# A two-layer decoder on one core: the fourth tile's attended batches added up by TensorE with the identity, and two feed-forward blocks put behind its projection

## The chip, the cores and the metric

The kernel runs on one core of a Trainium2 chip. The metric is the device time of one execution in microseconds (us), and less is better. The times are medians over several executions. The profile is one execution of its own, recorded by the hardware profiler.

## The reference

The reference is a decoder of two layers over 8 sequences of 56 tokens with 256 features each, and a context of 1500 rows per sequence. Each layer is a self-attention, a cross-attention over the context and a feed-forward part, each added to the stream `x`. Cut to the part that the change touches:

```python
x = x + _L0_attn_ref(_layernorm(x), ...)
x = x + _L0_xattn_ref(_layernorm(x), ctx_2048, mask, ...)
x = x + _L0_ffn_ref(_layernorm(x), ...)          # quantised, with a Hadamard transform
x = x + _L1_attn_ref(_layernorm(x), L1_attn_weight_qkv, L1_attn_weight_proj)
x = x + _L1_xattn_ref(_layernorm(x), ctx_2048, ...)   # adds one summary row per sequence, normalised
x = x + _L1_ffn_ref(_layernorm(x), L1_ffn_W1, L1_ffn_W2)

def _L1_ffn_ref(x, W1, W2):
    h = einsum('bsf', x, W1)           # 256 -> 1024
    a = gelu(clip(round(h / 0.1)) * 0.1)
    return einsum('bsd', a, W2)        # 1024 -> 256
```

The self-attention of the second layer (`_L1_attn_ref`) runs across the batch: a token attends to the tokens at the same position in its own and in earlier sequences. It has 16 heads of 16 features with 4 key/value heads. For a token of the last tile that is a weighted sum of up to 8 value rows of 256 numbers (after the key/value heads are repeated), followed by a 256x256 projection.

## The kernel before

The 448 tokens are four tiles of 112 (two sequences each), numbered 0 to 3. `TT` is 112, `D` is 256, `P` is 128, `DC` is 2 (halves of the features), `FC` is 8 (blocks of the 1024 hidden features). Each engine has its own program, written out by hand, and runs it strictly in that order. The engines meet through counting semaphores: `pe.wait_ge(s_acc, 4)` holds TensorE's queue until `s_acc` has reached 4.

A long loop over the context makes up most of the time. Inside it, the chain of the second layer is worked off for tiles 0 to 2, twelve steps behind each other. Tile 3 is the last, and the loop is over when its chain runs, so its steps stand at the end of each engine's program. The change is there, in the last 25 us.

The steps of that end, in the order of the chain of tile 3:

- VectorE multiplies the softmax weights `p1` with the values `kv1` for all 8 batches at once into `prod` (112 rows of 8 x 256 numbers, `attend`, L1115). `prod` is a part of the buffer `wraw`, so the profile calls it `wraw`.
- VectorE halves it three times: 1024 + 1024 numbers (`halve`, L1123), 512 + 512 (L1127), and 256 + 256 into `acc` (`gather`, L1130; the profile calls it `xn`), which counts `s_acc` up to 4.
- TensorE turns `acc` (`turn_attended(3)`, L1655: two transposes of 112 x 128 into `T0`), ScalarE copies the result out of PSUM (`move_aT`, L585), and TensorE projects it (`project_attended(3)`, L1661).
- VectorE adds the projection to the stream (`add_proj(3)`, L1134), and a row of normalisations follows on VectorE and GpSimd (`add_summary`, `scale_summary`, `add_normalised`, `normalise7`, L1156). Two `last_add` calls (L1165) of tiles 0 and 1 stand in between, each of which waits for the second feed-forward layer of its tile (`s_fo`).
- TensorE turns the normalised rows (`turn_x7(3)`, L1667), ScalarE copies them (L589), and the feed-forward part of tile 3 follows in four quarters (L1868, L725, L1319, L730, L1875), then the last addition and the output.

TensorE also works off the second feed-forward layer of tiles 0 to 2 here. `hidden_part(t, half)` (L1775) is half of that layer for a tile: four matmuls that contract 128 hidden features each, giving 112 x 256. There are six such parts. `keep_warm(n)` (L1724) are n matmuls whose results nobody reads. ScalarE's queue at this place is `gelu(1)`, `move_aT(3)`, `gelu(2)`, `move_x7T(3)`.

A matmul on 32-bit operands stands in the profile as two records, a transpose of 32-bit data as one.

Of the kernel before, what the change touches and what calls it, by code (L numbers as in the profile page):

```python
# [6 lines left out]
ALU = mybir.AluOpType  # L7
# [7 lines left out]
P = 128  # L15
D = 256
DC = D // P
B, S = 8, 56
TOK = B * S
NT = 4  # L20
TT = TOK // NT
# [27 lines left out]
def decoder(nc, x, ctx_t, mask, wqk, wvp, wo, hbias, mats, qkv1, proj1, gate, up, down, w1, w2, rows, single, cols,  # L49
            scal, consts, out):  # L50
    with ExitStack() as ctx:
        def sb(name, shape, dt=F32):
            return ctx.enter_context(nc.sbuf_tensor(name, shape, dt))
# [40 lines left out]
        ident = cst[:, 0:P]  # L94
# [71 lines left out]
        kv1 = sb("kv1", [TT, 2, B, 64])  # L166
        prod = wraw[0:TT, 2, :]
        s1 = sb("s1", [TT, B * 16])
        p1 = sb("p1", [TT, B * 16])
# [20 lines left out]
        T0, T1 = pst[:, 0, :], pst[:, 1, :]  # L190
# [552 lines left out]
        def _(dve):  # L743
            chain = [0]

            def link(ins):

                chain[0] += 1
                ins.then_inc(s_dve, 1)
                dve.wait_ge(s_dve, chain[0])  # L750
# [352 lines left out]
            def weights(t):  # L1103

                n = 2 * t + 2
                dve.wait_ge(s_e1, t + 1)
                pv = p1[:, 0:16 * n].rearrange("p (b m) -> p b m", m=16)
                link(nc.vector.tensor_reduce(out=su1[:, :], in_=pv.rearrange("p b m -> p m b"), axis=AX.X, op=ALU.add))
                link(nc.vector.reciprocal(ri1[:, :], su1[:, :]))
                link(nc.vector.tensor_tensor(pv, pv, ri1[:, :].unsqueeze(1).to_broadcast([TT, n, 16]), ALU.mult))  # L1110

            def attend(t):

                n = 2 * t + 2
                link(nc.vector.tensor_tensor(prod[:, 0:n * D].rearrange("p (m r d) -> p m r d", r=4, d=16),  # L1115
                                             p1[:, 0:16 * n].rearrange("p (m r) -> p m r", r=4).unsqueeze(3).to_broadcast([TT, 4 * n, 4, 16]),
                                             kv1[:, 1, 0:n, :].rearrange("p b (k d) -> p (b k) d", d=16).unsqueeze(2).to_broadcast([TT, 4 * n, 4, 16]),
                                             ALU.mult))

            def halve(t):  # L1120

                if t == 3:
                    link(nc.vector.tensor_tensor(prod[:, 0:4 * D], prod[:, 0:4 * D], prod[:, 4 * D:8 * D], ALU.add))  # L1123
                if t == 2:
                    link(nc.vector.tensor_tensor(prod[:, 0:2 * D], prod[:, 0:2 * D], prod[:, 4 * D:6 * D], ALU.add))
                if t >= 1:
                    link(nc.vector.tensor_tensor(prod[:, 0:2 * D], prod[:, 0:2 * D], prod[:, 2 * D:4 * D], ALU.add))  # L1127

            def gather(t):
                nc.vector.tensor_tensor(acc, prod[:, 0:D], prod[:, D:2 * D], ALU.add).then_inc(s_acc, 1)  # L1130
# [27 lines left out]
            def clip_hidden(t, half):  # L1158
                dve.wait_ge(s_z, 2 * t + half + 1)
                link(nc.vector.tensor_scalar(hz[t][:, half, :], hz[t][:, half, :], MAGIC + 32767.0, MAGIC - 32768.0, ALU.min, ALU.max))  # L1160
                nc.vector.tensor_scalar(hz[t][:, half, :], hz[t][:, half, :], -MAGIC, 0.1, ALU.add, ALU.mult).then_inc(s_hq, 1)
# [10 lines left out]
            def early(t, o):  # L1172
                if o == 1:
                    divide(t)
                if o == 2:
                    centre_delta(t)
                if o == 4:
                    tangent_to_silu(t)
                    times_up(t)
                    butterfly(t, 0)  # L1180
                if o == 8:
                    normalise4(t)
                if o == 9:
                    score(t)
                if o == 10:
                    weights(t)
                    attend(t)
                    halve(t)
                    gather(t)
                if o == 12:  # L1190
                    add_summary(t)
                    scale_summary(t)
# [52 lines left out]
            weights(2)  # L1245
            attend(2)
            halve(2)
            clip(PAIRS - 2)
            gather(2)
# [51 lines left out]
            total(3, 0, 8)  # L1301
            below(3)
            weights(3)
            attend(3)
            halve(3)
            gather(3)
            clip_hidden(2, 0)
            clip_hidden(2, 1)
            add_proj(3)
# [15 lines left out]
        def _(pe):  # L1325
# [324 lines left out]
            def turn_attended(t):  # L1650
                pe.wait_ge(s_acc, t + 1)
                if t < 2:
                    pe.wait_ge(s_sye, t + 1)
                for c in range(DC):
                    last = nc.tensor.transpose(bank_at[t][:, c * TT:(c + 1) * TT], acc[:, c * P:(c + 1) * P], ident[0:TT, 0:TT])  # L1655
                last.then_inc(s_aT, 1)

            def project_attended(t):
                pe.wait_ge(s_ae, t + 1)
                for c in range(DC):  # L1660
                    last = nc.tensor.matmul(bank_pr[t][0:TT, 0:D], aT[:, c, :], proj1_sb[:, c, :], start=(c == 0), stop=(c == DC - 1))  # L1661
                last.then_inc(s_pr, 1)

            def turn_x7(t):
                pe.wait_ge(s_x7n, t + 1)
                for c in range(DC):
                    last = nc.tensor.transpose(bank_x7[t][:, c * TT:(c + 1) * TT], x7n[t][:, c * P:(c + 1) * P], ident[0:TT, 0:TT])  # L1667
                last.then_inc(s_x7t, 1)
# [52 lines left out]
            def keep_warm(n):  # L1721

                for _ in range(n):
                    nc.tensor.matmul(kvb, identb[:, :], wter[:, 0, 0:512], start=True, stop=True)  # L1724

            for s in range(PAIRS - 2):
                u, r = s // 2, s % 2
# [44 lines left out]
            def hidden_part(t, half):  # L1772
                pe.wait_ge(s_hg, 2 * t + 1 + half)
                for f in range(4 * half, 4 * half + 4):
                    last = nc.tensor.matmul(bank_fo[t][0:TT, 0:D], hz[t][:, half, (f % 4) * TT:(f % 4 + 1) * TT], w2_sb[:, f, :],  # L1775
                                            start=(f == 0), stop=(f == FC - 1))
                if half:
                    last.then_inc(s_fo, 1)
# [15 lines left out]
            for c in range(DC):  # L1794
                last = nc.tensor.matmul(A3[0:TT, 0:D], ctxT[:, c, :], mats_sb[:, WO, c, :], start=False, stop=(c == DC - 1))
# [30 lines left out]
            for c in range(DC):  # L1826
                last = nc.tensor.matmul(T1[0:TT, 0:D], x4T[:, c, :], qkv1_sb[:, c, 0:D], start=(c == 0), stop=(c == DC - 1))
# [3 lines left out]
            for b in range(2):  # L1831
                for c in range(DC):
                    last = nc.tensor.matmul(pvb[0:TT, b * P:(b + 1) * P], tw[:, c, b, :, :].rearrange("p r s -> p (r s)"),
                                            qkv1_sb[:, c, D:384], start=(c == 0), stop=(c == DC - 1))
            last.then_inc(s_qkv, 1)
            pe.wait_ge(s_ws, 8)
            for m in range(DC):
                for c in range(DC):
                    last = nc.tensor.matmul(A0[:, 2 * m:2 * m + 2], mats_sb[:, WIN, c, m * P:(m + 1) * P], wbar[:, c, 6:8],
                                            start=(c == 0), stop=(c == DC - 1))  # L1840
# [5 lines left out]
            for c in range(DC):  # L1846
                last = nc.tensor.matmul(A1[0:TT, 0:D], xbe[:, c, :], mats_sb[:, WOUT, c, :], start=False, stop=(c == DC - 1))
            last.then_inc(s_sy, 1)
            hidden(2, 1)
            pe.wait_ge(s_kve, 7)  # L1850
            hidden_part(0, 0)
            hidden_part(0, 1)
            pe.wait_ge(s_z, 5)
            hidden_part(1, 0)
            keep_warm(2)
            turn_attended(3)
            keep_warm(1)
            project_attended(3)
            hidden_part(1, 1)
            hidden_part(2, 0)  # L1860
            hidden_part(2, 1)
            keep_warm(2)
            turn_x7(3)
            keep_warm(1)
            pe.wait_ge(s_x7e, 4)
            for f in range(FC):
                for c in range(DC):
                    last = nc.tensor.matmul(bank_quarter[f // 2][:, (f % 2) * TT:(f % 2 + 1) * TT], w1_sb[:, c, f * P:(f + 1) * P], x7T[:, c, :],  # L1868
                                            start=(c == 0), stop=(c == DC - 1))
                if f % 2:  # L1870
                    last.then_inc(s_h, 1)
            for f in range(FC):
                if f % 2 == 0:
                    pe.wait_ge(s_hg, 7 + f // 2)
                last = nc.tensor.matmul(bank_fo[3][0:TT, 0:D], quarter[f // 2][:, (f % 2) * TT:(f % 2 + 1) * TT], w2_sb[:, f, :],  # L1875
                                        start=(f == 0), stop=(f == FC - 1))
# [78 lines left out]
```

## Time and profile before

| | us |
|---|---|
| median of 3 runs | 480.02 |
| the three runs | 478.85, 480.02, 481.45 |
| the profiled execution, its device time | 479.93 |
| its span, first to last instruction | 478.1 |
| TensorE busy (matmuls) | 459.2 (96%) |
| VectorE busy | 353.9 (74%) |
| ScalarE busy | 303.4 (63%) |
| GpSimd busy | 22.1 (5%) |

The span leaves out 1.8 us that lie around the instructions. In the rows, PE is TensorE, DVE is VectorE, ACT is ScalarE, POOL is GpSimd. The times of matmuls overlap: the next one starts while the one before is still being drained. What a group of matmuls takes from TensorE's queue is therefore read from the start of the group to the start of the next, not from its duration.

### The profile page before, as it was taken

The numbers are of one execution on the slowest core, as the hardware profiler recorded it, in microseconds if no ns is written. First come the engines' busy times: TensorE is split into PE (matmuls) and PEld (weight loads), VectorE is DVE, ScalarE is ACT, GpSimd is POOL, SyncE is SP. The second block draws the span as 40 slices with busy tenths as digits, with TensorE's granted clock in tenths as the row PEclk, the third lists the DMA queues.
The fourth block names the chain that finished last, engine by engine and source line by source line (L and its number), as shares of the span: only waits on it lengthen the run. The fifth ranks groups of instructions, "written<-read, shape, count | busy, mean of one in ns | idle before, by whom it ended". The sixth has DMA issues, their size and how long they took to land.

```text
span 478.1 us, 16294 instructions
## 1 busy us (share of the span) xinstructions
PE 459.2 (96%) x7019; PEld 401.4 (84%) x7023; DVE 353.9 (74%) x758; ACT 303.4 (63%) x577; POOL 22.1 (5%) x45
## 2 busy tenths in 40 slices
PE   7999999999988999999999999999999999789996
PEld 3999999999877888888888889888888888667775
DVE  6676887887737776567876688887698886788783
ACT  4777788778646566667567666567666665436622
POOL 2000000000100000000000010000011000010010
PEclk9999999999999999999999999999999999899999
DMA  6476452110601111221020121020111110000001
GB/s 192 138 252 219 171 175 88 34 45 24 232 0 46 46 46 46 51 85 46 3 87 10 45 70 34 28 58 34 46 53 39 46 46 3 3 1 3 0 1 38
DMA packets 12235, 30.85 MB, mean 65 GB/s; under 512 B 1666, under 2 KB 4867, under 8 KB 11396
## 3 DMA queue, kind: packets, MB, share of 16 engines
q1 hardware_dynamic: 11716, 29.08, 19.1%
q8 instruction: 56, 0.92, 0.8%
q0 software_dynamic: 192, 0.51, 0.3%
q10 hardware_dynamic: 256, 0.23, 0.1%
q14 instruction: 15, 0.12, 0.1%
HBM read 29.35 MB, written 0.46 MB: 62 GB/s over the span
## 4 chain that ended last, share of the span: by engine, by line
PE 75%; DVE 17%; issue 3%; ACT 3%; POOL 1%; DMA 1%; DVEq 0%; ACTq 0%; POOLq 0%
PE psb L1442 11%; PE psa L1452 11%; PE psa L1516 9%; PE psa L1361 8%; PE psb L1534 8%; PE psa L1374 4%; PE pst L1383 4%; PE psb L1414 3%; PE psa L1394 3%; PE pst L1599 1%; PE psb L1405 1%; PE pst L1579 1%; DVE scratch L957 1%; DVE st L781 1%; DVE whd L1049 1%
## 5 line engine op out<-in xcount | busy, mean ns | idle before, releaser
L1452 PE MATMUL psa<-wkv,cx 128*125 128x256 f32 x552 | 74.9, 284 | 1.0 <-ACT smem L647 0.7
L1442 PE MATMUL psb<-cx,wkv 128*128 128x500 f32 x276 | 74.5, 405 | 0.0
L1452 PEld LDWEIGHTS psa<-wkv,cx 128*125 128x125 f32 x552 | 69.5, 186 | 3.1 <-ACT smem L647 0.8
L1442 PEld LDWEIGHTS psb<-cx,wkv 128*128 128x128 f32 x276 | 48.3, 188 | 11.5
L1516 PE MATMUL psa<-qb,kx 32*125 32x112 f32 x1536 | 54.7, 279 | 2.2 <-ACT shared L648 1.1
L1516 PEld LDWEIGHTS psa<-qb,kx 32*125 32x125 f32 x1536 | 46.4, 183 | 6.5 <-issue 3.1
L984 DVE TENSOR_SCALAR shared<-shared,top 125x896 f32<-125x896 f32 x48 | 30.8, 684 | 27.6 <-ACT shared L648 27.3
L499 ACT ACTIVATE vmem<-psa 125x512 f32<-125x512 f32 x43 | 25.7, 598 | 30.0 <-PE psa L1452 30.0
L1361 PE MATMUL psa<-cx 128*128 128x448 f32 x192 | 43.1, 373 | 0.4 <-DVE cx L788 0.4
L647 ACT ACTIVATE shared<-psa 125x448 f32<-125x448 f32 x24 | 13.1, 545 | 42.7 <-PE psa L1516 42.7
L1361 PEld LDWEIGHTS psa<-cx 128*128 128x128 f32 x192 | 34.8, 188 | 3.5 <-DVE cx L788 0.9
L984 DVE TENSOR_SCALAR smem<-smem,top 125x896 f32<-125x896 f32 x48 | 30.7, 682 | 8.4 <-ACT smem L648 8.3
L818 DVE TENSOR_TENSOR cx<-ring,cx 128x1000 fp32r<-128x1000 f32 x24 | 28.7, 1196 | 7.7 <-ACT cx L421 7.6
L492 ACT ACTIVATE kx<-psb,cols_sb 128x500 f32<-128x500 f32 x46 | 31.4, 682 | 2.6 <-PE psb L1442 2.6
L321 POOL TENSOR_TENSOR rs<-nx,half 112x1 f32<-112x1 f32 (+1 forms) x29 | 17.7, 611 | 323.9 <-DVE nx L783 319.0
L957 DVE CUSTOM_DVE_ANT_0 scratch<-ring,cw 128x500 f32<-128x500 f32 x48 | 32.3, 673 | 0.1
L648 ACT ACTIVATE shared<-psa 125x1344 f32<-125x1344 f32 x24 | 30.9, 1287 | 0.0
L405 ACT ACTIVATE shared<-shared,negmax 112x112 f32<-112x112 f32 x64 | 24.1, 378 | 9.1 <-DVE negmax L857 9.1
L648 ACT ACTIVATE smem<-psa 125x1344 f32<-125x1344 f32 x23 | 29.6, 1289 | 0.0
L1534 PE MATMUL psb<-shared,vmem 125*32 125x56 f32 x1536 | 24.3, 216 | 1.8 <-DVE shared L984 1.8
L1534 PEld LDWEIGHTS psb<-shared,vmem 125*32 125x32 f32 x1536 | 20.7, 111 | 6.1 <-issue 4.2
L1374 PE MATMUL psa<-wkv,cx 128*112 128x256 f32 x192 | 25.2, 280 | 0.0
(342 smaller groups left out, 845.6 us busy)
## 6 DMA issues: line engine op xcount, KB each, us to landing
ring<-ctx_t_dram SPq DMA_DIRECT2D x24, 500.0 KB, 3.5
whd<-wqk_dram SPq DMA_DIRECT2D x16, 256.0 KB, 2.7
qb<-wvp_dram SPq DMA_DIRECT2D x8, 256.0 KB, 3.0
whd<-wo_dram SPq DMA_DIRECT2D x16, 128.0 KB, 2.6
wraw<-w_dram SPq DMA_DIRECT2D x2, 1024.0 KB, 5.8
mats_sb<-mats_dram SPq DMA_DIRECT2D x1, 1536.0 KB, 8.1
wraw<-gate_dram SPq DMA_DIRECT2D x1, 1024.0 KB, 6.8
wraw<-up_dram SPq DMA_DIRECT2D x1, 1024.0 KB, 7.1
```

Of the source, the lines that this page charges most:

```text
L492: nc.scalar.activation(kx[u % 2][:, m, :], bank[:, 0:UT], ACT.Identity, bias=cols_sb[:, 1, m:m + 1]).then_inc(s_ke, 1)
L499: nc.scalar.activation(vu[u % 2][:, 2 * r:2 * r + 2, :, 0:XD], bank[0:CT, :].rearrange("p (t h d) -> p t h d", t=2, d=XD), ACT.Copy).then_ ...
L648: nc.scalar.activation(ex[s % 2][:, 1:4, :], psa[0:CT, 1:4, 0:448], ACT.Exp, scale=0.25).then_inc(s_ex, 1)
L818: nc.vector.tensor_tensor(cx[LO][u % 2][:, :, :], ctxs[u % 3], cx[HI][u % 2][:, :, :].bitcast(F32), ALU.subtract).then_inc(s_cx, 1)
L957: nc.vector.tensor_tensor_reduce(out=(wscr if u < B * UPB - 1 else wend)[:, c, :], in0=ctxs[u % 3][:, c, :], in1=cw[:, (u % UPB) * UT:(u % ...
L984: nc.vector.tensor_scalar(half, half, top[:, pp // 2 // UPB, key:key + 1], 1.0 / ECLIP, ALU.min, ALU.max).then_inc(s_clip, 1)
L1361: last = nc.tensor.matmul(PS[0][:, part, 0:TOK], cq[a][h % 2][:, (c * 2 + part) * P:(c * 2 + part + 1) * P], x0[b][:, c, :], start=(a == b ...
L1374: last = nc.tensor.matmul(A2[0:TT, i * D:(i + 1) * D], x0[b][:, c, t * TT:(t + 1) * TT], wkv[a][:, j % 2, c, :], start=(a == b and c == 0) ...
L1442: last = nc.tensor.matmul(bank[:, 0:UT], wkv[a][:, 0, c, m * P:(m + 1) * P], cx[b][u % 2][:, c, :], start=(a == b and c == 0), stop=(a == ...
L1452: last = nc.tensor.matmul(bank[0:CT, t * D:(t + 1) * D], cx[b][u % 2][:, c, a0:a0 + CT], wkv[a][:, 1, c, :], start=(a == b and c == 0), st ...
L1516: last = nc.tensor.matmul(psa[0:CT, g, t * 224 + c * 112:t * 224 + (c + 1) * 112], kx[u % 2][32 * g:32 * g + 32, c, a0:a0 + CT], qb[32 * g ...
L1534: last = nc.tensor.matmul(pvb[32 * i:32 * i + 32, q * S:(q + 1) * S], vu[u % 2][:, 2 * r + t, 4 * q + i, :], ex[pp % 2][:, g, a0:a0 + S], ...
```

## The change

The fourth tile no longer goes through `attend`, `halve` and `gather`. VectorE multiplies in four steps of two batches each (`attend3(k)`, 112 x 512 numbers), and each step counts `s_acc` up by one. TensorE takes each batch out of `prod` as the stationary operand, multiplies it with the 112x112 identity, and lets all eight batches accumulate in `T0`, two halves of the features apart. So `T0` holds the transposed sum, as it did after the transposes. These are 16 matmuls on 32-bit operands.

The order on TensorE changes as well. Only the first of the six parts, `hidden_part(0, 0)`, stays ahead of this sum. `hidden_part(0, 1)` and `hidden_part(1, 0)` move behind `project_attended(3)`, where `hidden_part(1, 1)`, `(2, 0)` and `(2, 1)` already were. Two calls of `keep_warm(2)` go.

```diff
+            def attend3(k):
+                nc.vector.tensor_tensor(prod[:, 2 * k * D:2 * (k + 1) * D].rearrange("p (m r d) -> p m r d", r=4, d=16),
+                                        p1[:, 32 * k:32 * (k + 1)].rearrange("p (m r) -> p m r", r=4).unsqueeze(3).to_broadcast([TT, 8, 4, 16]),
+                                        kv1[:, 1, 2 * k:2 * k + 2, :].rearrange("p b (k d) -> p (b k) d", d=16).unsqueeze(2).to_broadcast([TT, 8, 4, 16]),
+                                        ALU.mult).then_inc(s_acc, 1)
+
             def halve(t):
 
-                if t == 3:
-                    link(nc.vector.tensor_tensor(prod[:, 0:4 * D], prod[:, 0:4 * D], prod[:, 4 * D:8 * D], ALU.add))
                 if t == 2:
...
             weights(3)
-            attend(3)
-            halve(3)
-            gather(3)
+            for k in range(4):
+                attend3(k)
             clip_hidden(2, 0)
...
             hidden_part(0, 0)
+            for k in range(4):
+                pe.wait_ge(s_acc, 4 + k)
+                for b in (2 * k, 2 * k + 1):
+                    for c in range(DC):
+                        last = nc.tensor.matmul(T0[:, c * TT:(c + 1) * TT], prod[:, b * D + c * P:b * D + (c + 1) * P], ident[0:TT, 0:TT],
+                                                start=(b == 0 and c == 0), stop=(b == B - 1 and c == DC - 1), skip_group_check=True)
+            last.then_inc(s_aT, 1)
+            keep_warm(1)
+            project_attended(3)
             hidden_part(0, 1)
             pe.wait_ge(s_z, 5)
             hidden_part(1, 0)
-            keep_warm(2)
-            turn_attended(3)
-            keep_warm(1)
-            project_attended(3)
             hidden_part(1, 1)
             hidden_part(2, 0)
             hidden_part(2, 1)
-            keep_warm(2)
             turn_x7(3)
```

The order of the instructions on VectorE, from the multiplication of the softmax weights to the addition of the projection, before (L1115 is `attend`, L1160 and L1161 are `clip_hidden` of tile 2, L1134 is `add_proj(3)`):

```order
L1110 TENSOR_TENSOR p<-p,ri 112x128
L1115 TENSOR_TENSOR wraw<-p,kv 112x2048
L1123 TENSOR_TENSOR wraw<-wraw 112x1024
L1127 TENSOR_TENSOR wraw<-wraw 112x512
L1130 TENSOR_TENSOR xn<-wraw 112x256
L1160 TENSOR_SCALAR kx<-kx 128x448
```

and now, where L1121 is `attend3` and L1164 is `clip_hidden`:

```order
L1110 TENSOR_TENSOR p<-p,ri 112x128
L1121 TENSOR_TENSOR wraw<-p,kv 112x512 x4
L1164 TENSOR_SCALAR kx<-kx 128x448
L1165 TENSOR_SCALAR kx<-kx 128x448
L1164 TENSOR_SCALAR kx<-kx 128x448
```

The three additions are gone from VectorE and the multiplication stands in four pieces.

TensorE's order from `hidden_part(0, 0)` to `turn_x7(3)`, before (L1775 is `hidden_part`, L1724 `keep_warm`, L1655 `turn_attended(3)`, L1661 `project_attended(3)`, L1667 `turn_x7(3)`; an order row counts a matmul once):

```order
L1775 MATMUL psa<-wraw,qb 112x256 [waits s_hg,s_z]
L1775 MATMUL psa<-wraw,qb 112x256 x3
L1724 MATMUL psb<-wter,identb 128x512 x2
L1655 MATMUL pst<-cst,xn 128x112 [waits s_acc]
L1655 MATMUL pst<-cst,xn 128x112
L1724 MATMUL psb<-wter,identb 128x512
L1661 MATMUL pst<-proj_sb,xnT 112x256 [waits s_ae]
L1661 MATMUL pst<-proj_sb,xnT 112x256
L1775 MATMUL psa<-wraw,qb 112x256 [waits s_hg]
L1775 MATMUL psa<-wraw,qb 112x256 x3
```

and now, where L1778 is `hidden_part`, L1859 the new sum, L1727 `keep_warm` and L1664 `project_attended(3)`:

```order
L1778 MATMUL psb<-wraw,qb 112x256 x3
L1859 MATMUL pst<-cst,wraw 128x112 [waits s_acc]
L1859 MATMUL pst<-cst,wraw 128x112 x3
L1859 MATMUL pst<-cst,wraw 128x112 [waits s_acc]
L1859 MATMUL pst<-cst,wraw 128x112 x3
L1859 MATMUL pst<-cst,wraw 128x112 [waits s_acc]
L1859 MATMUL pst<-cst,wraw 128x112 x3
L1859 MATMUL pst<-cst,wraw 128x112 [waits s_acc]
L1859 MATMUL pst<-cst,wraw 128x112 x3
L1727 MATMUL psb<-wter,identb 128x512
L1664 MATMUL pst<-proj_sb,xnT 112x256 [waits s_ae]
```

Two transposes have become sixteen matmuls in four groups, and one part instead of three stands ahead of them. What stands on TensorE between the projection and `turn_x7(3)` (L1670) is now:

```order
L1664 MATMUL pst<-proj_sb,xnT 112x256
L1778 MATMUL psb<-wraw,qb 112x256 [waits s_hg]
L1778 MATMUL psb<-wraw,qb 112x256 x3
L1778 MATMUL psa<-wraw,qb 112x256 [waits s_hg,s_z]
L1778 MATMUL psa<-wraw,qb 112x256 x3
L1778 MATMUL psa<-wraw,qb 112x256 [waits s_hg]
L1778 MATMUL psa<-wraw,qb 112x256 x3
L1778 MATMUL psa<-wraw,kx 112x256 [waits s_hg]
L1778 MATMUL psa<-wraw,kx 112x256 x3
L1778 MATMUL psa<-wraw,kx 112x256 [waits s_hg]
L1778 MATMUL psa<-wraw,kx 112x256 x3
L1670 MATMUL pst<-cst,wraw 128x112 [waits s_x7n]
```

Five parts stand there, where three parts and two `keep_warm` matmuls stood. Nothing else moves on any engine.

## Rows read from the trace of the kernel before

**Rows 1.** The page: the span, and the granted clock in 40 slices.

```profile
span 478.1 us, 16294 instructions
...
PEclk9999999999999999999999999999999999899999
```

**Rows 2.** Chain that ended last, in order of time: start us, us, what.

```profile
456.53 1.73 PE psa L1775 x8
...
458.69 0.21 PE pst L1655 x2
...
466.78 0.42 DVE wraw L1156
...
467.25 0.42 PE pst L1667 x2
```

**Rows 3.** Timeline, TensorE, 440 us on: start us, us, what [idle before, releaser].

```profile
451.14 1.93 PE L1678 MATMUL psa<-xnT,wraw 128*128 128x112 f32 x16
452.91 3.62 PE L1775 MATMUL psb<-wraw,qb 128*112 128x256 f32 x16
456.37 1.89 PE L1775 MATMUL psa<-wraw,qb 128*112 128x256 f32 x8
...
458.53 0.36 PE L1655 MATMUL pst<-cst,xn 112*128 112x112 f32 x2
...
459.33 1.12 PE L1661 MATMUL pst<-proj_sb,xnT 128*112 128x256 f32 x4 [0.23 <-ACT xnT L585]
460.29 1.89 PE L1775 MATMUL psa<-wraw,qb 128*112 128x256 f32 x8
...
465.47 0.59 PE L1724 MATMUL psb<-wter,identb 128*128 128x512 bf16 x2
467.25 0.41 PE L1667 MATMUL pst<-cst,wraw 112*128 112x112 f32 x2 [1.19 <-DVE wraw L1156]
...
468.11 2.04 PE L1868 MATMUL psa<-xnT,wraw 128*128 128x112 f32 x16 [0.23 <-ACT xnT L589]
```

**Rows 4.** Timeline, VectorE, 440 us on, same columns.

```profile
453.50 2.29 DVE L1115 TENSOR_TENSOR wraw<-p,kv 112x2048 f32<-112x2048 f32 x1
455.82 1.22 DVE L1123 TENSOR_TENSOR wraw<-wraw 112x1024 f32<-112x1024 f32 x1
457.08 0.69 DVE L1127 TENSOR_TENSOR wraw<-wraw 112x512 f32<-112x512 f32 x1
457.81 0.42 DVE L1130 TENSOR_TENSOR xn<-wraw 112x256 f32<-112x256 f32 x1
...
458.57 0.39 DVE L1161 TENSOR_SCALAR kx<-kx 128x448 f32<-128x448 f32 x1
458.88 0.39 DVE L1160 TENSOR_SCALAR kx<-kx 128x448 f32<-128x448 f32 x1
...
460.49 0.42 DVE L1134 TENSOR_TENSOR xs<-xs,pst 112x256 f32<-112x256 f32 x1 [0.80 <-PE pst L1661]
...
466.04 0.41 DVE L1165 TENSOR_TENSOR xs<-xs,psb 112x256 f32<-112x256 f32 x1
466.37 0.42 DVE L1165 TENSOR_TENSOR xs<-xs,psa 112x256 f32<-112x256 f32 x1
...
469.77 0.28 DVE L1319 TENSOR_SCALAR kx<-kx 128x224 f32<-128x224 f32 x1 [2.25 <-ACT kx L725]
```

**Rows 5.** Timeline, ScalarE, 440 us on: the two copies out of PSUM.

```profile
458.92 0.36 ACT L585 ACTIVATE xnT<-pst 128x224 f32<-128x224 f32 x1 [2.90 <-PE pst L1655]
...
467.70 0.36 ACT L589 ACTIVATE xnT<-pst 128x224 f32<-128x224 f32 x1 [6.96 <-PE pst L1667]
```

**Rows 6.** Timeline, TensorE, first layer's attention, where L1414 is four matmuls.

```profile
19.74 1.15 PE L1414 MATMUL psb<-shared,vmem 112*128 112x112 f32 x8
20.66 2.72 PE L1361 MATMUL psa<-cx 128*128 128x448 f32 x12
```

**Rows 7.** Waits from 440 us on: who waited for whom, us, times, longest.

```profile
PE pst L1667 <- DVE wraw L1156: 1.2, 1, 1.2
```

## The prediction

> **What bounds the kernel now.** I read the page first. The span is 478.1 us, and the granted TensorE clock is at full (2.4 GHz) in all slices but one, which is far ahead of the end [rows 1]. The change touches only the last 25 us, so the question is how the end hangs together. The chain in order of time gives it [rows 2]. It runs through the parts of the second feed-forward layer (L1775) up to 458.26, through the two transposes of the attended tile (L1655), over ScalarE into the projection, then through VectorE's normalisations to L1156 at 466.78, and into the transposes L1667 at 467.25. From there everything is one serial chain to the end of the span.
>
> Then I read TensorE's own timeline there [rows 3]. The parts of 452.91 and 456.37 lie back to back. VectorE's sum is ready at 457.81 + 0.42 = 458.23 [rows 4], and TensorE's part before the transposes ends at 456.53 + 1.73 = 458.26 [rows 2]. So two things end together here. Behind the projection it is different. Three parts take TensorE from 460.29 to 465.47, two spare matmuls follow, and then TensorE waits 1.19 us for L1156 [rows 3, 7]. VectorE's chain ends last there, and TensorE's queue has a slack of about 1.8 us (465.47 to 467.25), since the spare matmuls need not be there. The argument turns on this slack, because the change hands TensorE more work ahead of that point.
>
> **VectorE's side.** Removed are the addition L1123 (1.22 us), L1127 (0.69) and L1130 (0.42), and the multiplication of 2048 numbers (2.29) is cut in four [rows 4]. A piece is 112x512, and L1127 has that shape: 0.69 us. The pieces don't wait for each other. Two neighbours that don't (L1161 at 458.57 with 0.39, the next at 458.88) start 0.31 apart, 0.08 less than the duration [rows 4], so I take a pitch of 0.61. The pieces end at 454.19, 454.80, 455.41 and 456.02. If they followed each other at 0.73, as the linked ones (457.08 to 457.81), the last would end at 456.38. The whole sum was ready at 458.23, so VectorE is done with its share 2.2 us earlier.
>
> **TensorE's side, the sum.** `hidden_part(0, 0)` starts at 452.91 as before. A part takes (456.37 - 452.91) / 2 = 1.73 us, so the queue is free for the sum at 454.64. A group is four matmuls with a stationary operand of 112x128 and a moving one of 112x112, in 32 bits. Exactly that shape runs in the first layer: L1414 starts at 19.74 and the next group at 20.66, 0.92 us for four matmuls, with a start from idle in it [rows 6]. L1678 has the same columns with 128 rows: 451.14 to 452.91 is 1.77 for eight matmuls, 0.221 each [rows 3]. I take 0.221, as the new groups run without a stop, and keep 0.23 for the range. Sixteen are 3.54 us (3.68 by the other row). The groups start at 454.64, 455.53, 456.41 and 457.30. Their products are ready at 454.19, 454.80, 455.41 and 456.02, so TensorE never waits for VectorE. The sum is bound by TensorE and its queue leaves it at 458.18.
>
> Here a rule of the Trainium skill can be held against the rows. The row says 1.77 / 16 = 111 ns for each of the two records of such a matmul. The page "TensorE: Matmul & The Clock Gate", section "LDWEIGHTS (loading the stationary operand)", says that a load takes as long as the stationary operand has columns, over 1.2 GHz, and that its rows don't matter. For 128 columns that is an estimate of 107 ns, and 32 of them are 3.41 us in place of 3.54. By that rule, the trace agrees, and the new shape with 112 rows is not cheaper.
>
> **What the path gains up to the projection.** The last matmul of the sum ends about 0.16 after the queue has left it (L1678: 1.93 long, 1.77 to the next) [rows 3], so at 458.34. The transposes ended at 458.53 + 0.36 = 458.89 [rows 3]. That is 0.55 earlier. The rest keeps its spacing: copy (458.92) [rows 5], projection (459.33), next part (460.29) [rows 3], addition (460.49) [rows 4]. So the projection starts at 458.78, the next part at 459.74, and `add_proj(3)` at 459.94. The chain of VectorE then ends with L1156 at 467.20 - 0.55 = 466.65. The one `keep_warm` matmul beside the copy fits into that gap, as it did.
>
> **What TensorE does until then.** Five parts stand behind the projection now: 5 x 1.73 = 8.65 us. They take the queue from 459.74 to 468.39. The normalised rows are ready at 466.65, but `turn_x7(3)` stands behind the five parts and starts at 468.39. Before it started at 467.25. That is +1.14 us. Its results end 0.36 later when the queue was busy before it (L1655), and 0.41 later from idle (L1667) [rows 3], which takes 0.05 back: +1.1 us. Where three parts were covered by VectorE's 6.7 us chain (460.49 to 467.20), five are not. Of the work between 452.91 and the turn, TensorE gets 3.54 us for the sum in place of two transposes, and this uses up its 1.8 us of slack and more.
>
> The two `last_add` calls in VectorE's chain wait for `hidden_part(0, 1)` and `(1, 1)`. These end at about 461.6 and 465.1 now (459.74 + 1.73 and + 3 x 1.73, with the tail of 0.16). VectorE reaches the calls at 466.04 and 466.37 less 0.55, so they cost nothing, with 0.7 us to spare [rows 4]. The addition of tile 2 has to wait for the last part, to 468.55, ahead of the first rounding of a quarter, which moves from 469.77 to 470.9 [rows 4]; it is hidden. ScalarE's second copy (467.70) moves with the transposes [rows 5]. The removed `keep_warm` matmuls cost nothing, since parts stand in their place and TensorE idles less than before.
>
> **The sum.** -2.2 us for VectorE, which nobody waits for; -0.55 for the projection; +1.1 for `turn_x7(3)` and all behind it. The span goes from 478.1 to 479.2, the profiled execution from 479.93 to 481.0. That execution lies 0.1 under the median of the runs, so I predict 480.02 + 1.1 = 481.1 us.
>
> **Rivals.**
>
> *The sum's matmuls are cheap* (chance 0.10). A matmul with 112 moving columns might take no more than a transpose of the same tile, 0.21 / 2 = 0.105 us [rows 2]. Then the groups wait for VectorE, the last is through at about 456.6, the five parts start 1.40 later at 458.0 and end at 466.7, and the turn comes 0.6 us earlier than now: 479.4. Break-even is at 0.22 - 1.1 / 16 = 0.15 us for a matmul. Both rows of the same columns (0.221, 0.23) speak against it.
>
> The same page of the Trainium skill has a rule that leads here, in its section "Back-to-back issue gap": the columns over 2.4 GHz and 2.5 ns, an estimate of 49 ns a record and about 1.6 us for all 32. The 111 ns of L1678's row is not that, so I give it no more than this case's chance.
>
> *The sum's matmuls are dear, and it is slower by more than can be overlooked* (0.07). Four groups each behind a wait could run like unoverlapped ones. The upper row is a 256-column matmul, 1.73 / 4 = 0.433 us. Then the sum takes 6.9 us and the turn comes at +4.5: 484.5. It decides from 0.30 us per matmul on (+2.4 us). Against it: the products are ready 0.4 us and more ahead of each group, so nothing is to be waited for.
>
> *TensorE's queue is not the bound* (0.03). If the five parts fitted under VectorE's chain, the gain of 0.55 at the projection would reach the end: 479.5. For that a part would have to take 6.9 / 5 = 1.38 us, and the parts shown take 1.73 each.
>
> **How the numbers follow.** The forecast has 0.80, its own range is 480.6 to 481.8 (the matmul at 0.21 to 0.25 us and some run-to-run scatter). A measurement of this kernel can tell about 0.5% (2.4 us) from no change; the three runs lie 2.6 us apart. The forecast lies at +0.23%, inside that. Faster by over 0.5%: 0.04, for a low median in the cheap cases. Slower by over 0.5%: 0.13, the dear case and a high median on top of the forecast. Within: 0.83. The range for 8 in 10 takes in the cheap case's edge and a part of the dear one: 479.4 to 482.8.
>
> **What the profile after would show.** Four multiplications of about 0.69 us on VectorE, the last over by 456.1. Sixteen matmuls in 32 records from 454.6 to 458.2 without an idle stretch between groups. The projection about 0.55 us earlier. Five parts back to back to 468.4, and `turn_x7(3)` directly behind them, with the wait of 1.19 us on L1156 gone, and VectorE idle about 1.7 us in its place. The end of the chain passes over the parts, not over VectorE's normalisations. I am wrong if the pitch of the sum's matmuls differs from 0.22 us, if a part takes another time, or if TensorE's stretches of 452.91 or 459.7 start elsewhere.

## The result

| | before | changed |
|---|---|---|
| median of 12 runs, us | 479.98 | 482.41 |
| lowest and highest, us | 478.84, 481.45 | 480.14, 484.02 |
| span of the profiled execution, us | 478.1 | 479.4 |
| TensorE busy, us | 459.2 | 461.5 |
| VectorE busy, us | 353.9 | 351.8 |

The ratio is 1.0044, with a 95% interval of 1.0025 to 1.0063. The change made the kernel slower. It lies inside the range given for 8 in 10 (479.4 to 482.8) and above the forecast's own range (480.6 to 481.8), and 2.4 us is twice the 1.1 us of the forecast. The profile shows 1.3 us more span. So there are two questions: whether the mechanism is the predicted one, and where the other half comes from.

This is TensorE's timeline of the changed kernel (start us, us, what, idle before). It answers to [rows 3]. L1778 is `hidden_part`, L1859 the new sum, L1664 the projection, L1670 `turn_x7(3)`, L1875 the first matmuls of the quarters.

```profile
453.12 1.89 PE L1778 MATMUL psb<-wraw,qb 128*112 128x256 f32 x8
454.85 3.72 PE L1859 MATMUL pst<-cst,wraw 112*128 112x112 f32 x32
459.02 1.12 PE L1664 MATMUL pst<-proj_sb,xnT 128*112 128x256 f32 x4 [0.45 <-ACT xnT L585]
459.98 1.89 PE L1778 MATMUL psb<-wraw,qb 128*112 128x256 f32 x8
461.70 3.62 PE L1778 MATMUL psa<-wraw,qb 128*112 128x256 f32 x16
465.16 3.62 PE L1778 MATMUL psa<-wraw,kx 128*112 128x256 f32 x16
468.61 0.36 PE L1670 MATMUL pst<-cst,wraw 112*128 112x112 f32 x2
468.80 0.38 PE L1727 MATMUL psb<-wter,identb 128*128 128x512 bf16 x1
469.41 2.04 PE L1875 MATMUL psa<-xnT,wraw 128*128 128x112 f32 x16 [0.23 <-ACT xnT L589]
```

The reader is to see that nothing stands in brackets before L1859 and before L1670: the sum starts right behind the first part, and `turn_x7(3)` right behind the fifth. The wait of 1.19 us in [rows 3, 7] is gone. Everything in this execution lies 0.21 us later already at the first part (453.12 against 452.91), which the change has no share in, so I count from the start of `hidden_part(0, 0)`:

| after the start of `hidden_part(0, 0)`, us | before | predicted | changed |
|---|---|---|---|
| projection | 6.42 | 5.87 | 5.90 |
| part behind the projection | 7.38 | 6.83 | 6.86 |
| normalised rows ready | 14.29 | 13.74 | 13.76 |
| `turn_x7(3)` | 14.34 | 15.48 | 15.49 |
| last addition starts | 22.51 | 23.6 | 23.61 |

The last row is read from VectorE's last instruction, first before and then changed:

```profile
475.42 0.42 DVE L1165 TENSOR_TENSOR xs<-xs,pst 112x256 f32<-112x256 f32 x1 [2.39 <-PE pst L1875]
476.73 0.42 DVE L1169 TENSOR_TENSOR xs<-xs,pst 112x256 f32<-112x256 f32 x1 [2.39 <-PE pst L1882]
```

VectorE's side (it answers to [rows 4]; L1121 is `attend3`, L1160 the last step of the normalisations, L1169 `last_add`):

```profile
453.71 2.50 DVE L1121 TENSOR_TENSOR wraw<-p,kv 112x512 f32<-112x512 f32 x4
...
460.18 0.42 DVE L1138 TENSOR_TENSOR xs<-xs,pst 112x256 f32<-112x256 f32 x1 [2.51 <-PE pst L1664]
...
466.47 0.41 DVE L1160 TENSOR_SCALAR wraw<-xs,mv,rs 112x256 f32<-112x256 f32 x1
468.81 0.42 DVE L1169 TENSOR_TENSOR xs<-xs,psa 112x256 f32<-112x256 f32 x1 [1.93 <-PE psa L1778]
```

VectorE is through with its four pieces in 2.50 us instead of 4.73, then waits 2.51 us for the projection, and has the normalised rows ready at 466.88. TensorE takes them at 468.61. The chain that ended last (start us, us, what) now passes only over TensorE there, and over ScalarE's two copies:

```profile
453.29 1.73 PE psb L1778 x8
455.02 3.57 PE pst L1859 x32
...
459.02 1.12 PE pst L1664 x4
460.14 1.73 PE psb L1778 x8
461.87 6.91 PE psa L1778 x32
468.77 0.21 PE pst L1670 x2
```

In [rows 2] the normalisations of VectorE (L1156) stood between the projection and the transposes. They have left the chain.

### The profile page after: what moved, and what is told of

The parts are those of the page before. It is cut to its first block, busy times and chain, and to the rows that moved or that the text cites. A ratio compares the mean times of both kernels' runs of the same rounds, so it can differ in the third digit from the quotient of the medians.

```text
span 479.4 us, 16346 instructions
## 1 busy us (share of the span) xinstructions
PE 461.5 (96%) x7045; PEld 404.7 (84%) x7049; DVE 351.8 (73%) x758; ACT 303.6 (63%) x577; POOL 22.1 (5%) x45
## 4 chain that ended last, share of the span: by engine, by line
PE 76%; DVE 16%; ACT 3%; issue 3%; POOL 1%; DMA 1%; DVEq 0%; ACTq 0%; POOLq 0%
PE psb L1445 11%; PE psa L1455 11%; PE psa L1519 9%; PE psb L1537 8%; PE psa L1364 7%; PE psa L1377 4%; PE pst L1386 4%; PE psb L1417 3%; PE psa L1397 2%; PE psa L1778 1%; PE pst L1602 1%; PE pst L1582 1%; DVE scratch L957 1%; PE psb L1408 1%; DVE whd L1049 1%
```

## The experiments

Ten experiments ran, in three groups. The kernel of before ran beside each group: 481.38 us (35 runs), 481.35 (25) and 481.19 (23). All but one compute the whole reference; **One part left out** leaves out half of tile 2's second feed-forward layer.

**Both kernels again.** No edit in either.

> The kernel of before, unchanged, against itself, to see the granted clock of each of its runs. Theory A (queue): the change costs 1.2 us on TensorE's queue, and what the medians differ by beyond that (2.4 us against 1.2) is how often TensorE's clock is halved for a stretch, which happens to both kernels at random. Then the runs of this kernel fall on levels some 1.1 us apart that go with the mean clock: about 478.9 at 1.000, 480.0 at 0.996, 481.4 at 0.993 or below, and each level is 1.2 us under the changed kernel's at the same clock (480.1, 481.3, 482.4). The ratio is 1.000 within 0.003. Theory B (clock by the change): this kernel's runs are all at 0.993 or above and mostly at 0.996 or above, and the changed kernel's keep lying at 0.993 and under. Theory C (a hidden cost): at the same clock the two kernels differ by 2 us or more.

> The changed kernel, unchanged, beside the kernel of before on the same chip. Theory A (queue): ratio 1.0025 (+1.2 us) when both kernels meet the same number of half-clock stretches, and between 1.000 and 1.005 with their scatter; at the same clock +1.2 us. Theory B (clock by the change): ratio 1.005 again, with a mean clock of its runs below 0.993. Theory C (a hidden cost): ratio 1.005 at the same clock. In the profile turn_x7(3) starts directly behind the five parts, 15.5 us after hidden_part(0, 0) starts.

Measured: before 481.28 us (12 runs), ratio to the kernel of before 1.0008 (0.9992 to 1.0023). Changed 482.36 us (12 runs), ratio 1.0018 (1.0000 to 1.0036). So it is the kernel of before that measured differently the first time, 479.98, against 481.2 to 481.4 in all later groups. The changed kernel has the same median as at first, 482.41 and 482.36. The runs of both fall on levels. Here are all runs of the kernel of before from the three groups and its rerun (95) and the changed kernel's 24. The 12 runs of before in the result are not among them, since no clock is on record for them:

| mean granted clock of the run | before, median us (runs) | changed, median us (runs) | difference |
|---|---|---|---|
| 1.000 | 478.98 (7) | 480.06 (3) | 1.08 |
| 0.996 | 480.15 (16) | 481.26 (4) | 1.11 |
| 0.993 (0.992) | 481.30 (50) | 482.36 (11) | 1.06 |
| 0.989 | 482.60 (22) | 483.66 (6) | 1.06 |

At the same clock the change costs 1.06 to 1.11 us on each level. Theory C (a hidden cost of 2 us) falls. Theory B (the change lowers the clock) falls as well: the kernel of before is at 0.993 or below in 72 of 95 runs, the changed one in 17 of 24.

Where the clock goes is in the profiled execution of the kernel of before at 0.993 (stretch, length, TensorE busy and instructions, granted clock, DMA share, GB/s). These are two stretches of waiting, each with the stretch behind it:

```profile
409.00:413.00 4.00, 1.44 (x57) 1.00 0.00 0
413.00:418.00 5.00, 4.67 (x136) 0.66 0.02 3
425.00:428.00 3.00, 1.33 (x11) 1.00 0.00 0
428.00:432.00 4.00, 4.00 (x40) 0.58 0.00 0
```

TensorE is busy 1.44 of 4 us, and then its clock is at the lower of its two levels (1.2 in place of 2.4 GHz) for most of the next 5 us. The same happens again at 428. In the execution that [rows 1] show, whose mean clock was 0.996, the second wait was no shorter and the clock stayed up behind it:

```profile
425.00:428.00 3.00, 1.32 (x12) 1.00 0.00 0
428.00:432.00 4.00, 4.00 (x54) 1.00 0.00 0
```

The changed kernel at 0.993 shows the same two places as the kernel of before at 0.993:

```profile
409.00:413.00 4.00, 1.62 (x72) 1.00 0.00 0
413.00:418.00 5.00, 4.48 (x135) 0.66 0.01 3
...
428.00:432.00 4.00, 4.00 (x41) 0.60 0.00 0
453.00:479.00 26.00, 24.29 (x149) 1.00 0.05 14
```

Both places lie ahead of the changed code, and the changed stretch itself has the full clock (last row). The profiled executions fit the levels: those at 0.996 (before, changed, one part left out, gaps filled) have the first fall only, those at 0.993 (before and changed again, the sum alone) have both, and that of the division, at 1.000, has neither. No execution at 0.989 was profiled.

That TensorE's clock falls where it has waited is also what the Trainium skill says, page "TensorE: Matmul & The Clock Gate", Part 1: activity releases the throttle, and idling brings it back. The traces agree (1.44 of 4 us busy, then a granted clock of 0.66), and the rows above add that the second fall comes in some executions only.

**One part left out.** The sum and the order stay as changed. The kernel leaves out hidden features 0 to 511 of tile 2.

```diff
             hidden_part(1, 1)
-            hidden_part(2, 0)
-            hidden_part(2, 1)
+            pe.wait_ge(s_hg, 6)
+            for f in range(4, FC):
+                last = nc.tensor.matmul(bank_fo[2][0:TT, 0:D], hz[2][:, 1, (f % 4) * TT:(f % 4 + 1) * TT], w2_sb[:, f, :],
+                                        start=(f == 4), stop=(f == FC - 1))
+            last.then_inc(s_fo, 1)
             turn_x7(3)
```

> The changed kernel with the first four matmuls of the second feed-forward layer of tile 2 left out (hidden features 0 to 511 of that tile), so that TensorE has four parts behind the projection instead of five. Theory A (queue): turn_x7(3) no longer waits for TensorE; it starts when VectorE's normalisation is over, 13.8 us after hidden_part(0, 0) starts (before: 14.3, changed: 15.5), so the end comes 1.7 us earlier than in the changed kernel and 0.5 us earlier than before. Rival (VectorE's chain bounds it, its additions or normalisations got later): leaving the part out changes nothing, turn_x7(3) stays at 15.5 us. If the removed keep_warm matmuls or the clock were the cause, it would also stay above 14.3 us.

Measured: 480.90 us, ratio 0.9990 (0.9972 to 1.0009). TensorE's timeline (L1870 is the remaining half):

```profile
453.16 1.89 PE L1778 MATMUL psb<-wraw,qb 128*112 128x256 f32 x8
...
465.19 1.89 PE L1870 MATMUL psa<-wraw,kx 128*112 128x256 f32 x8
466.98 0.41 PE L1670 MATMUL pst<-cst,wraw 112*128 112x112 f32 x2
```

`turn_x7(3)` starts at 13.82, as expected: 0.5 us before where the kernel of before starts it. So the 0.5 us gained at the projection is real, and it was the fifth part that hid it. The interval alone would not tell this run from no change. The timeline does, and at the same clock of 0.993 it is 480.87 us (5 runs) against 481.30.

**The sum alone.** The sixteen matmuls stand where the transposes stood, behind three parts.

```diff
-            attend(3)
-            halve(3)
-            gather(3)
+            for k in range(4):
+                attend3(k)
...
             hidden_part(0, 0)
             hidden_part(0, 1)
             pe.wait_ge(s_z, 5)
             hidden_part(1, 0)
             keep_warm(2)
-            turn_attended(3)
+            for k in range(4):
+                pe.wait_ge(s_acc, 4 + k)
+                ...
             keep_warm(1)
             project_attended(3)
```

> The kernel of before with only the new sum: four multiplications, sixteen identity matmuls at the place of the two transposes, all three parts still ahead of them and the keep_warm matmuls kept. Theory A (TensorE's queue is what counts): the sum starts 5.6 us after hidden_part(0, 0) instead of 1.7 and takes 3.54, so the projection comes 3.3 us later than before, the three parts behind it are hidden under VectorE's normalisations again, and turn_x7(3) starts about 17.6 us after hidden_part(0, 0) (before 14.3, changed 15.5): +3.3 us against before at the same clock, ratio 1.007. Rival (what counts is that VectorE's sum is ready 2.2 us earlier): at most as slow as the changed kernel, +1.2 us.

Measured: 484.76 us (8 runs), ratio 1.0069 (1.0042 to 1.0096). At a clock of 1.000 it is 482.35 (2 runs) against 478.98, +3.4 us. The timeline:

```profile
454.37 3.62 PE L1778 MATMUL psb<-wraw,qb 128*112 128x256 f32 x16
457.83 1.89 PE L1778 MATMUL psa<-wraw,qb 128*112 128x256 f32 x8
...
459.99 3.72 PE L1863 MATMUL pst<-cst,wraw 112*128 112x112 f32 x32
...
472.08 0.41 PE L1670 MATMUL pst<-cst,wraw 112*128 112x112 f32 x2 [1.19 <-DVE wraw L1160]
```

VectorE is 2.2 us earlier here as well, and it helps nothing. The parts of this run start at 454.37, so `turn_x7(3)` is at 17.71, expected 17.6. The wait of 1.19 us on VectorE is back, since three parts are hidden again.

**The order alone.** The old transposes with the new order.

```diff
             hidden_part(0, 0)
+            turn_attended(3)
+            keep_warm(1)
+            project_attended(3)
             hidden_part(0, 1)
             pe.wait_ge(s_z, 5)
             hidden_part(1, 0)
-            keep_warm(2)
-            turn_attended(3)
-            keep_warm(1)
-            project_attended(3)
             hidden_part(1, 1)
             hidden_part(2, 0)
             hidden_part(2, 1)
-            keep_warm(2)
             turn_x7(3)
```

> The kernel of before with only the new order: two transposes of VectorE's sum, with only hidden_part(0, 0) ahead of them, five parts between the projection and turn_x7(3), and the same keep_warm calls removed as in the change. Theory A: TensorE waits 3.6 us for VectorE's sum, the projection comes about 0.2 us earlier than before, and the five parts end 15.8 us after hidden_part(0, 0) starts: +1.4 to 1.5 us against before at the same clock. If TensorE's clock is halved after that wait, the parts that run at half clock add up to 1.7 us more, and the granted clock of the stretch shows it. Rival (the order costs nothing, the identity matmuls do): turn_x7(3) stays at 14.3 us.

Measured: 485.33 us (6 runs), ratio 1.0095 (1.0072 to 1.0118), no run above a clock of 0.989. The profiled one is the slowest of them, at 0.982:

```profile
455.34 1.89 PE L1775 MATMUL psb<-wraw,qb 128*112 128x256 f32 x8
460.72 0.64 PE L1655 MATMUL pst<-cst,xn 112*128 112x112 f32 x2 [3.49 <-DVE xn L1130]
...
463.64 3.62 PE L1775 MATMUL psb<-wraw,qb 128*112 128x256 f32 x8
467.06 3.69 PE L1775 MATMUL psa<-wraw,qb 128*112 128x256 f32 x16
...
474.03 0.36 PE L1667 MATMUL pst<-cst,wraw 112*128 112x112 f32 x2
```

and its granted clock, in the columns of the stretches above:

```profile
457.00:460.00 3.00, 0.23 (x2) 1.00 0.00 0
...
461.00:467.00 6.00, 5.55 (x14) 0.50 0.01 3
```

TensorE waits 3.49 us for the sum, and the clock is then at half until 467. I had allowed 1.7 us for it. A part takes 3.42 us there (463.64 to 467.06) instead of 1.73. `turn_x7(3)` is at 18.7 in this execution, beyond the 15.8 to 17.5 that I expected. The direction is the expected one. The clock's price in it was 2.9 us (18.7 against the 15.8 without it). The medians show the same two parts: at a clock of 0.989 the run has 484.46 us (2 runs) against 482.60, 1.9 us more where 1.4 to 1.5 were expected, and the rest of the 4 us goes with the lower clock. With this order, then, it matters that the new sum gives TensorE work: the changed kernel has the same order and the full clock from 453 on.

**The two gaps filled.** The changed kernel, with a matmul of a part in place of `keep_warm(1)` beside each of ScalarE's copies. `part_piece(t, f0, f1)` is the part of `hidden_part` for the blocks `f0` to `f1 - 1`.

```diff
             last.then_inc(s_aT, 1)
-            keep_warm(1)
+            part_piece(0, 4, 5)
             project_attended(3)
-            hidden_part(0, 1)
+            part_piece(0, 5, 8)
...
-            hidden_part(2, 1)
+            part_piece(2, 4, 7)
             turn_x7(3)
-            keep_warm(1)
+            part_piece(2, 7, 8)
```

> The changed kernel with two matmuls of the parts put into the two gaps in which TensorE waits for ScalarE's copy, in place of the keep_warm matmul there: the first matmul of hidden_part(0, 1) ahead of the projection, the last one of hidden_part(2, 1) behind turn_x7(3). The work is the same. Theory A: each takes 0.43 us out of the queue where it binds, so turn_x7(3) starts 14.6 us after hidden_part(0, 0) (changed 15.5, before 14.3), 0.87 us less than in the changed kernel and 0.3 us more than in the kernel of before; ratio 1.0005. Rival (TensorE's queue isn't the bound): no change against the changed kernel, ratio 1.002.

Measured: 481.91 us, ratio 1.0016 (0.9998 to 1.0035). The first part starts at 453.01 in its timeline:

```profile
453.01 1.89 PE L1778 MATMUL psb<-wraw,qb 128*112 128x256 f32 x8
454.74 3.72 PE L1867 MATMUL pst<-cst,wraw 112*128 112x112 f32 x32
458.30 0.60 PE L1786 MATMUL psb<-wraw,qb 128*112 128x256 f32 x2
458.91 1.12 PE L1664 MATMUL pst<-proj_sb,xnT 128*112 128x256 f32 x4
...
467.63 0.36 PE L1670 MATMUL pst<-cst,wraw 112*128 112x112 f32 x2
467.83 0.60 PE L1786 MATMUL psa<-wraw,kx 128*112 128x256 f32 x2
468.44 2.04 PE L1883 MATMUL psa<-xnT,wraw 128*128 128x112 f32 x16
```

`turn_x7(3)` starts at 14.62, expected 14.6. The same work in another order gives back 0.87 us, two times 0.43. The ratio, expected at 1.0005, can't tell this from no change against the changed kernel (six of its twelve runs were at 0.989). At 0.996 it is 480.24 (2 runs) against 481.26 of the changed kernel and 480.15 of before.

**A division between both.** VectorE adds once, TensorE sums four batches behind two parts.

```diff
-            for k in range(4):
-                attend3(k)
+            attend(3)
+            for k in range(2):
+                nc.vector.tensor_tensor(prod[:, 2 * k * D:2 * (k + 1) * D], prod[:, 2 * k * D:2 * (k + 1) * D],
+                                        prod[:, (2 * k + 4) * D:(2 * k + 6) * D], ALU.add).then_inc(s_acc, 1)
...
             hidden_part(0, 0)
-            for k in range(4):
+            hidden_part(0, 1)
+            for k in range(2):
                 pe.wait_ge(s_acc, 4 + k)
...
             project_attended(3)
-            hidden_part(0, 1)
```

> A division between the two: VectorE multiplies all eight batches at once (2.29 us) and adds the upper four to the lower four in two pieces of 112x512 (0.61 to 0.69 us each), TensorE adds the remaining four with eight identity matmuls in two groups, behind two parts instead of one; four parts stand behind the projection. Theory A (queue): sums ready at 3.0 and 3.7 us after the multiplication starts, TensorE through with them about 0.45 us earlier than the transposes of before, four parts (6.9 us) just fit under VectorE's normalisations, and turn_x7(3) starts about 13.9 us after hidden_part(0, 0) (before 14.3, changed 15.5): 0.4 us faster than before and 1.6 us faster than the changed kernel, ratio 0.999. Rival (the identity matmuls as such cost more than their queue time): it stays slower than before, ratio 1.002 or more.

Measured: 481.23 us, ratio 0.9993 (0.9974 to 1.0013). `turn_x7(3)` is at 14.08: 1.4 us less than changed and 0.26 less than before, where I had expected 0.4.

```profile
452.24 3.62 PE L1780 MATMUL psb<-wraw,qb 128*112 128x256 f32 x16
455.91 2.04 PE L1862 MATMUL pst<-cst,wraw 112*128 112x112 f32 x16
...
466.32 0.41 PE L1672 MATMUL pst<-cst,wraw 112*128 112x112 f32 x2
```

and VectorE's two additions (L1310):

```profile
455.16 1.29 DVE L1310 TENSOR_TENSOR wraw<-wraw 112x512 f32<-112x512 f32 x2
```

The two parts end their turn at 455.70, but VectorE's first addition (0.69 us) is ready at 455.85, so the sum starts 0.2 us later than I had counted. The interval does not tell this kernel from the one before, but its upper end, 1.0013, lies under the 1.002 of the rival: the identity matmuls are not dear as such.

**TensorE kept busy ahead.** The division, and then each of the two kernels, with 18 more matmuls in and beside the two waits ahead of the clock's falls. All three kernels get these lines:

```diff
             weighted_values(PAIRS - 3)
+            keep_warm(4)
             scores(PAIRS - 1)
+            keep_warm(7)
             weighted_values(PAIRS - 2)
...
-            keep_warm(3)
+            keep_warm(6)
             pe.wait_ge(s_sye, 3)
             spread_scale(3)
+            keep_warm(2)
             turn_xq(3)
+            keep_warm(2)
```

> The kernel of the division (VectorE adds once, eight identity matmuls, two parts ahead) with 18 more keep_warm matmuls, 14 of them in the two stretches of 409 to 413 and 425 to 428 us in which TensorE waits and behind which its clock was granted at half for 3.4 us, and the rest beside them. Theory A says that the levels on which the runs of every kernel here fall (about 1.1 us apart, at a mean clock of 1.000, 0.996, 0.993 and 0.989) come from half-clock stretches behind such waits, ahead of the changed place. Then more runs lie at 1.000 and 0.996, and the median falls from about 481.3 to 479.0 to 480.2, ratio 0.996. Rival (the levels have another cause, or TensorE's waits are too short for it): the levels stay as often as they are, and the 18 matmuls cost what of them is not hidden, up to 1 us.

> The kernel of before with the same additional keep_warm calls as in the run half_warm, and nothing of the change. Theory A (the levels come from half-clock stretches behind TensorE's waits at 409 to 413 and 425 to 428 us): most runs lie at a mean clock of 1.000 and the median is about 479.0 us, the kernel of before's level at 1.000, ratio 0.995. Rival (half_warm was faster by the divided sum): the median stays at 481, ratio 0.999 or more.

> The changed kernel with the same additional keep_warm calls. With the half-clock stretches mostly gone from both, the change can be measured with little scatter: theory A wants a median of about 480.1 us, 1.1 us (0.23%) above before_warm. Theory B (the change itself costs clock): it lies 2 us or more above before_warm, with fewer runs at 1.000.

| with the added matmuls | median us | range | ratio to before (interval) | runs at 1.000 |
|---|---|---|---|---|
| before | 479.12 | 478.86 to 480.56 | 0.9967 (0.9948 to 0.9985) | 11 of 12 |
| changed | 480.09 | 479.93 to 481.65 | 0.9987 (0.9972 to 1.0002) | 9 of 12 |
| division | 478.62 | 478.50 to 480.40 | 0.9955 (0.9939 to 0.9971) | 9 of 12 |

The stretches of the division with them, in the columns used above:

```profile
409.00:413.00 4.00, 3.69 (x67) 1.00 0.00 0
413.00:418.00 5.00, 4.61 (x140) 1.00 0.01 3
425.00:428.00 3.00, 2.87 (x34) 1.00 0.00 0
428.00:432.00 4.00, 4.00 (x42) 1.00 0.00 0
```

The clock stays up, and the levels are mostly gone. The change now measures 480.09 - 479.12 = 0.97 us by the medians, and at a clock of 1.000 the runs don't overlap: 478.86 to 479.41 before, 479.93 to 480.18 changed. The division with the added matmuls is the fastest kernel here, 2.7 us faster than the kernel of before. It is 0.5 us faster than before with them, though the two ran in different groups; the timelines show 0.28 of this at the transposes (14.06 against 14.34), and the rest is not explained.

## Why the prediction came out as it did

**The mechanism is the predicted one.** The sum was predicted at 3.54 us of TensorE's queue and took 3.56 (455.91 to 459.47 in the repeated execution of the changed kernel; 3.57 in the chain shown above). TensorE never waited for VectorE in it. The projection came 0.52 us earlier (0.55 predicted), the five parts took 8.63 us (8.65), and `turn_x7(3)` came 1.15 us later (1.14). The last addition came 1.10 us later (1.1). Leaving one part out turned the loss into the gain at the projection, filling the gaps gave back 0.87 of the 1.15 us, and the sum alone behind three parts cost three times as much. Together they show that TensorE's queue sets this end with the sum in it, and that VectorE's 2.2 us are worth no more than the 0.5 at the projection. One smaller step was off: VectorE's idle time ahead of tile 2's addition was forecast at 1.7 us and was 1.93. It costs nothing.

**The rivals.** Cheap identity matmuls: excluded by the 32 records, which start 111 ns apart. So the 49 ns a record of the Trainium skill (page "TensorE: Matmul & The Clock Gate", "Back-to-back issue gap") do not price this stream; the page gives that figure for the isolated gap, and says that it is too low for small matmuls that come with weight loads. Dear ones: excluded too, at 0.22 us a matmul and no wait between the groups. A queue that is not the bound: excluded by the part left out and by the filled gaps.

**What missed is the size against the first measurement.** I forecast +1.1 us and 2.4 were measured. The step at fault is the one that set the forecast on the median of 480.02 (479.98 with 12 runs). I took the runs' spread of 2.6 us as scatter, and did not see that it consists of levels 1.1 to 1.3 us apart, which the runs take by how often TensorE's clock falls ahead of the change. The single low slice of [rows 1] was such a fall, and I put it aside as far from the end. In the first comparison none of the 12 runs of before was above 481.45, where 22 of the later 95 were at the highest level, and four of the changed kernel's 12 were. Eight of those 12 runs took 478.84 to 480.26, the times of the two lowest levels, where 23 of the later 95 lay. So the measured 2.4 us are 1.1 of the change and 1.3 of how the runs of before fell on the levels. That 482.41 still lies in the range for 8 in 10 is luck in this respect: the range was drawn from a dear sum and unexplained scatter, not from these levels. At equal clock the change costs 1.06 to 1.11 us. The second measurement, with its ratio of 1.0018, and the one with the clock kept up (0.97 us, 0.20%) are both near the forecast of 0.23%.

**What stays open** is what decides in an execution whether the clock falls behind a given wait. The same code with the same wait fell in some executions and not in others. Why the first 12 runs of the kernel of before met so few falls is open as well, and so is where the third fall lies that the level of 0.989 suggests.

## What to carry to other kernels

Before work moves from a waiting engine to another, add up that engine's queue up to its next meeting point. A stage that looks like a chain through VectorE can turn into one through TensorE when matmuls are added (here a sum of 3.56 us against a slack of 1.8), and then the order of the queue, not the speed of the sum, decides. Fill gaps of a copy with work that has to be done anyway. And look at the granted clock of each run before a difference of a few tenths of a per cent is read: compare runs on the same level, or keep the clock up first.

## What the runs showed of the hardware

- A wait in which TensorE was busy 1.44 of 4 us was followed by half clock for about 3.4 us (a granted clock of 0.66 over 5 us). The levels of the runs lie 1.1 to 1.3 us apart, which fits one such stretch each. Behind a wait with 1.32 or 1.33 of 3 us busy the clock fell in some executions and not in others. Matmuls whose results nobody reads, put into and beside these waits, raised the runs of the kernel of before at a mean clock of 1.000 from 7 of 95 to 11 of 12.
- After a wait of 3.49 us, half clock held until about 467.2 in the one execution profiled (a granted clock of 0.68 in 460 to 461, 0.50 in 461 to 467, 0.91 in 467 to 468: together about 6.8 us at half), and a part took 3.42 us instead of 1.73.
- A matmul on 32-bit operands whose stationary operand has 128 columns holds TensorE's queue for 0.22 us, with 112 moving columns and with 112 or 128 rows alike. Its two records start 111 ns apart. In the sum each lasts 275 ns.
- Multiplications of 112x512 on VectorE that don't wait for each other start 0.60 us apart, 0.09 less than one lasts.
